# 32 of 416 edge columns fetched by one-hot matrix products in place of indirect transfers

**Profiler page.** One profiled execution on the slowest core, in us unless ns is written; L12 is line 12 of the kernel. 1 busy time (PEld: TensorE's weight loads), 2 busy tenths in 40 slices (PEclk: granted clock), 3 DMA queues, 4 the chain that ended last, 5 costly groups with the idle time before them and its releaser, 6 DMA issues.

```text
span 915.2 us, 8991 instructions
## 1 busy us (share of the span) xinstructions
PE 520.5 (57%) x2429; PEld 368.6 (40%) x2430; DVE 611.5 (67%) x1584; ACT 219.0 (24%) x489; POOL 576.4 (63%) x608
## 2 busy tenths in 40 slices
PE   8857649536760585727700257203996268888850
PEld 8847633213330244313400133102686156666640
DVE  5799963698972895869910997993675943333317
ACT  2305001132111210231100300211346233333324
POOL 1077777777777777777777777724700557777740
PEclk8555556667765565555755575656795589999985
DMA  7199110414411414123411423121181023323339
GB/s 169 29 329 388 34 26 24 148 27 146 154 35 26 146 28 162 26 40 134 162 26 27 141 76 113 26 99 51 30 302 71 0 72 95 97 94 97 96 110 368
DMA packets 46012, 96.70 MB, mean 106 GB/s; under 512 B 16680, under 2 KB 30201, under 8 KB 44570
## 3 DMA queue, kind: packets, MB, share of 16 engines
q1 hardware_dynamic: 21846, 65.38, 19.3%
q0 software_dynamic: 20384, 29.24, 13.4%
q10 hardware_dynamic: 3748, 1.70, 0.7%
HBM read 52.71 MB, written 44.52 MB: 106 GB/s over the span
## 4 chain that ended last, share of the span: by engine, by line
POOL 51%; issue 20%; PE 11%; DVE 11%; DMA 5%; ACT 1%; POOLq 0%; SPq 0%; DVEq 0%; ACTq 0%
POOL edge_buf L537 40%; POOL expert_rows L602 5%; POOL zd_rows L552 3%; POOL xn_grad L590 3%; PE bank L853 2%; PE bank L844 2%; DVE edge_buf L1423 2%; PE bank L1014 2%; PE bank L983 2%; DMA xn_grad<-xn_table,in_row 1%; PE bank L1029 1%; PE bank L1078 1%; DVE acc L1673 1%; DVE acc L1670 1%; DVE xT L1596 1%
## 5 line engine op out<-in xcount | busy, mean ns | idle before, releaser
L537 POOL DMA_INDIRECT edge_buf<-zu_table,src_i x416 | 393.5, 946 | 126.8 <-issue 126.8
L926 PE MATMUL bank<-wkv,xT 128*125 128x512 f32 x100 | 79.5, 938 | 85.6 <-DVE hbuf L1284 84.5
L969 PE MATMUL bank<-w_sb,hbuf 128*125 128x256 f32 x100 | 45.6, 603 | 94.9 <-DVE acc L1301 94.9
L1393 DVE TENSOR_TENSOR zd_buf<-bank,edge_buf 128x512 f32<-128x512 f32 (+1 forms) x54 | 33.6, 666 | 85.6 <-DMA edge_buf<-zu_table,src_i 83.6
L1634 DVE TENSOR_TENSOR zd_buf<-bank,hbuf 128x256 f32<-128x256 f32 x56 | 23.8, 424 | 79.0 <-PE bank L1088 79.0
L1423 DVE TENSOR_TENSOR_SCAN edge_buf<-bank,s_last,edge_buf 128x84 f32<-128x84 f32 (+1 forms) x272 | 74.2, 352 | 0.0
L1352 DVE TENSOR_TENSOR_SCAN zd_buf<-bank,z_last,zd_buf 128x84 f32<-128x84 f32 (+1 forms) x256 | 73.4, 367 | 0.0
L602 POOL DMA_INDIRECT expert_rows<-zd_buf,out_row x56 | 56.9, 1016 | 23.9 <-issue 14.9
L926 PEld LDWEIGHTS bank<-wkv,xT 128*125 128x125 f32 x100 | 25.2, 279 | 109.9 <-DVE hbuf L1284 85.8
L969 PEld LDWEIGHTS bank<-w_sb,hbuf 128*125 128x125 f32 x100 | 26.7, 291 | 104.6 <-DVE acc L1301 98.0
L590 POOL DMA_INDIRECT xn_grad<-xn_table,in_row x56 | 54.9, 980 | 21.3 <-issue 16.1
(11 more groups left out here) (367 smaller groups left out, 1106.3 us busy)
## 6 DMA issues: line engine op xcount, KB each, us to landing
zd_rows<-hbuf SPq DMA_DIRECT2D x1, 13312.0 KB, 47.2
edge_states<-edge_buf SPq DMA_DIRECT2D x4, 3024.0 KB, 10.4
zd_buf<-zd_rows SPq DMA_DIRECT2D x4, 2688.0 KB, 10.0
edge_buf<-zu_table,src_i POOLq DMA_INDIRECT x416, 2.4
edge_buf<-expert_rows SPq DMA_DIRECT2D x4, 1280.0 KB, 9.9
acc<-in_x SPq DMA_DIRECT2D x5, 560.0 KB
xn_table<-edge_buf SPq DMA_DIRECT2D x5, 560.0 KB
out<-acc SPq DMA_DIRECT2D x5, 560.0 KB
```

The source lines that it names most:

```text
L537: gp.indirect_dma_start(out=slot[c % 2][:, j, 0:KR], out_offset=None, in_=zu_dram, in_offset=bass.IndirectOffsetOnAxis(ap=src_i[:, AT[c] + ...
L926: mm(bank[t % 2][0:P, :], xT[:, c, t * P:(t + 1) * P], wkv[:, c, :], start=c == 0, stop=False)
L969: mm(y_psum, hT[:, g % 2, m, u * P:(u + 1) * P], w2_sb[:, m, :], start=m == 0, stop=False)
```

**Starting point.**

| | before |
|---|---|
| median of 3 runs | 917.06 us |
| profiled execution, its time and its span | 917.04 us, 915.2 us |
| PE, DVE, ACT, POOL busy | 57%, 67%, 24%, 63% |
| L537, the 416 transfers of `zs`: busy, idle before | 393.5 us, 126.8 us |
| share of the chain of waits on L537 | 40% |

**Computes.**

```python
xn = layernorm(x)                           # 3125 x 256
ZU = einsum('nd,kdr->knr', xn, U)           # per node 4 heads x 16 = 64 numbers
zs, zd = ZU[:, src, :], ZU[:, dst, :]       # one row of 64 for each end of each edge
logits = (zs * zd).sum(-1) / sqrt(16)
alpha  = exp(logits - seg_max[dst]) / seg_sum[dst]    # softmax over the edges of one target
agg    = segment_sum(alpha * zs, dst)
x = x + relu(gradient step of xn with agg) + mixer(xn)
out = x + moe(layernorm(x))                 # 8 experts, top 2
```

**Change tried.** Chunks 2, 3 and 4 get 72, 72 and 48 columns by transfers; their last 12, 12 and 8 columns, in units of 4 columns (512 edges), are fetched by PE from the table in SBUF. The table is split in three bf16 parts. For each unit and each of 25 tiles of 125 nodes, a matmul of 6-row codes gives 1 where edge and node meet and at most 0 elsewhere, ACT evicts it through Relu as a bf16 one-hot matrix, and two matmuls sum the table's parts into bank 2. At the end of a unit ACT copies the sums, PE joins the parts, and ACT places the rows in `edge_buf`. These 200 steps are placed by a table (`HOT_STEPS`): 75 ahead of the products of chunk 2, 48 behind them and 27 in the fill of chunk 3, 36 and 14 for chunk 4. DVE makes the codes and the split of the table once, after chunk 1 (`split_table`). The products of a chunk wait for its transfers and its placed rows. The mixer's matmuls on PE are interleaved with these steps in the order of the tables; the mixer's tiles use one bank instead of two, and the copy of `same` to PSUM is made chunk by chunk in `fill_rows`.

```diff
-              (1, 0, 0, 0, 0, 1, 1, 1, 1, 1, 0, 0),
-              (2, 1, 1, 1, 0, 1, 1, 1, 1, 1, 0, 0),
-              (2, 2, 2, 2, 0, 1, 1, 0, 0, 0, 0, 0),
+              (1, 0, 1, 1, 0, 1, 1, 1, 1, 1, 0, 0),
+              (1, 1, 1, 1, 0, 1, 1, 1, 1, 1, 0, 0),
+              (2, 1, 1, 1, 0, 1, 1, 1, 1, 0, 0, 0),
...
+UNIT = 4
+HOT_UNITS = (0, 0, 3, 3, 2, 0)
+POOL_COLS = tuple(n - UNIT * u for n, u in zip(SIZES, HOT_UNITS))
...
+HOT_STEPS = [(0,) * 12,
+             (0,) * 12,
+             (0, 10, 10, 55, 0, 0, 8, 8, 8, 8, 8, 8),
+             (7, 7, 7, 6, 0, 0, 6, 6, 6, 6, 6, 6),
+             (4, 4, 3, 3, 0, 0, 0, 0, 0, 0, 0, 0),
+             (0,) * 12]
...
             for c in range(2, C):
                 pool.wait_ge(state_stored[c - 2], 16)
-                gather(c, 0, SIZES[c])
+                gather(c, 0, POOL_COLS[c])
...
+            def copy_sums(u):
+                act.wait_ge(hot_taken, (u + 1) * T)
...
+                sc.activation(hot_sums[:, :], bank[2][:, :], ACT.Copy).then_inc(sums_copied, 1)
...
+            def make_hot(i):
+                u, t = i // T, i % T
+                if i == 0:
+                    keep_nodes()
+                if t == 0:
+                    act.wait_ge(code_turned, u + 1)
+                    sc.activation(unit_code[:, :], hot_bank[i % 2][0:CODE, :], ACT.Copy).then_inc(code_ready, 1)
+                act.wait_ge(code_met, i + 1)
+                if i >= HOT_RING:
+                    act.wait_ge(hot_taken, i - HOT_RING + 1)
+                sc.activation(hot[i % HOT_RING], hot_bank[i % 2][0:P, :], ACT.Relu).then_inc(hot_made, 1)
...
+            def meet_nodes(i):
+                if i >= 2:
+                    pe.wait_ge(hot_made, i - 1)
+                mm(hot_bank[i % 2][0:P, :], node_bits[i % T], unit_code[:, :], start=True, stop=True).then_inc(code_met, 1)
...
+            def pick_rows(i):
+                u, t = i // T, i % T
+                if i == 0:
+                    turn_nodes()
+                if t == 0:
+                    turn_unit(i)
+                    meet_nodes(i)
+                if t < T - 1:
+                    meet_nodes(i + 1)
...
+                pe.wait_ge(hot_made, i + 1)
+                mm(bank[2][:, :], zu_ends[:, t, :], hot[i % HOT_RING], start=t == 0, stop=False, skip_group_check=True)
+                last = mm(bank[2][0:KR, :], zu_mid[:, t, :], hot[i % HOT_RING], start=False, stop=t == T - 1, skip_group_check=True)
+                last.then_inc(hot_taken, 1)
+                if t == T - 1 and last_of_chunk(u):
+                    join_rows(u)
+
+            for c in range(C):
+                for step in range(STEPS):
+                    for u in background_units(c, step):
+                        if u == T:
+                            mix_up(0)
+                            mix_up(1)
+                        elif u > T:
+                            y = u - MIX_UNIT
+                            mix_down(y)
+                            if y % GT == GT - 1 and y // GT + 2 < G:
+                                pe.wait_ge(y_used, y + 1)
+                                mix_up(y // GT + 2)
+                    for i in hot_steps(c, step):
+                        pick_rows(i)
...
+            def split_table():
+                link(v.tensor_copy(zu_ends[:, :, 0:KR], zu_sb[0:P]))
+                link(v.tensor_tensor(zu_rest, zu_sb[0:P], zu_ends[:, :, 0:KR], ALU.subtract))
+                link(v.tensor_copy(zu_mid, zu_rest))
+                link(v.tensor_tensor(zu_ends[:, :, KR:2 * KR], zu_rest, zu_mid, ALU.subtract))
...
             def fill_rows(c):
...
+                link(v.tensor_copy(same_psum[:, 0:n], same[:, cs, 0]))
...
-                dve.wait_ge(zs_in[c], 16 * n)
+                dve.wait_ge(zs_in[c], 16 * POOL_COLS[c])
+                if HOT_UNITS[c]:
+                    dve.wait_ge(rows_placed, sum(HOT_UNITS[:c + 1]))
...
                 edge_chunk(c)
+                if c == HOT_FIRST:
+                    split_table()
```

More of the change, by code:

```diff
@@ L57 @@
               (0, 1, 1, 1, 0, 1, 1, 1, 1, 1, 1, 1),
[3 rows of a table removed]
[3 rows of a table added]
               (0,) * 12]
[L62 to L65, removed]
+UNIT = 4
+HOT_UNITS = (0, 0, 3, 3, 2, 0)
+POOL_COLS = tuple(n - UNIT * u for n, u in zip(SIZES, HOT_UNITS))
+UNITS = sum(HOT_UNITS)
+UNIT_CHUNK = [c for c in range(C) for _ in range(HOT_UNITS[c])]
+UNIT_COL = [POOL_COLS[c] + UNIT * i for c in range(C) for i in range(HOT_UNITS[c])]
+HOT_RING = 3
+CODE = 6
+HOT_FIRST = 1
+MID_T, MID_P = (T - 1) / 2.0, (P - 1) / 2.0
+HOT_STEPS = [(0,) * 12,
+             (0,) * 12,
[3 rows of a table added]
+             (0,) * 12]
 SCATTER_COL = 62
@@ L92, with hot_steps, last_of_chunk @@
 MIX_UNIT = T + 1
+def hot_steps(c, step):
+    first = sum(map(sum, HOT_STEPS[0:c])) + sum(HOT_STEPS[c][:step])
+    return range(first, first + HOT_STEPS[c][step])
+def last_of_chunk(u):
+    return u == UNITS - 1 or UNIT_CHUNK[u + 1] != UNIT_CHUNK[u]
 HALF = ((0, 313), (313, 312))
@@ L218, in build @@
         wmean = sb("wmean", [128, 2, 2 * H])
-        bqkv_row = sb("bqkv_row", [1, 3 * D])
+        hot_space = sb("hot_space", [128, 3 * D])
+        bqkv_row = hot_space[0:1, :]
+        hot = [hot_space[0:P, n * D:(n + 1) * D].bitcast(BF16) for n in range(HOT_RING)]
         bmean = sb("bmean", [1, 2 * H])
-        bias_row = sb("bias_row", [1, 3 * D])
+        sum_space = sb("sum_space", [128, 3 * D])
+        bias_row = sum_space[0:1, :]
+        hot_sums = sum_space[:, 0:2 * D]
+        halves = sum_space[:, 2 * D:2 * D + KR]
+        edge_code = small[:, 2 * CE * K:2 * CE * K + UNITS * UNIT * CODE].rearrange("p (j f) -> p j f", f=CODE)
+        node_at = 2 * CE * K + UNITS * UNIT * CODE
+        node_code = small[0:P, node_at:node_at + T * CODE].rearrange("p (t f) -> p t f", f=CODE)
+        unit_code = sb("unit_code", [CODE, 128 * UNIT], BF16)
         bias_rest = xn_grad[0:1, 0:3 * D]
@@ L278, in build @@
         src_i = sb("src_i", [Q, EP], I32)
[L279 to L286, removed]
+        edge_prep = sb("edge_prep", [Q, 4 * EP])
+        edge_rem = sb("edge_rem", [Q, 2 * EP])
+        rem_f = edge_rem[:, 0:EP]
+        rem_bits = edge_rem[:, EP:2 * EP].bitcast(BF16)
+        quo_b, rem_b = (rem_bits[:, n * EP:(n + 1) * EP].rearrange("p (j a) -> p j a", a=1) for n in range(2))
+        dst_i = edge_prep[:, 0:EP].bitcast(I32)
+        dst_f = edge_prep[:, EP:2 * EP]
+        quo_i = edge_prep[:, 2 * EP:3 * EP].bitcast(I32)
+        quo_f = edge_prep[:, 3 * EP:4 * EP]
+        zu_ends = edge_prep[0:P, :].bitcast(BF16)[:, 0:T * 2 * KR].rearrange("p (t f) -> p t f", f=2 * KR)
+        zu_mid = xn_grad[0:P, :].bitcast(BF16)[:, 0:T * KR].rearrange("p (t f) -> p t f", f=KR)
+        zu_rest = small[0:P, 0:T * KR].rearrange("p (t f) -> p t f", f=KR)
+        fix_f = edge_prep[:, 2 * EP:3 * EP]
         same = sb("same", [Q, EP, 1])
@@ L317, in build @@
         aggT = sb("aggT", [KR, 2, 2 * P])
+        code_bits = [edge_rem[0:CODE, :].bitcast(BF16), aggT[0:CODE, :, :].rearrange("p a n -> p (a n)").bitcast(BF16),
+                     rw_in[0:CODE, :].bitcast(BF16)]
+        node_bits = [code_bits[0][:, t * P:(t + 1) * P] for t in range(13)] \
+            + [code_bits[1][:, t * P:(t + 1) * P] for t in range(8)] + [code_bits[2][:, t * P:(t + 1) * P] for t in range(4)]
+        code_groups = [(code_bits[0], 0, 0, 4), (code_bits[0], 0, 4, 4), (code_bits[0], 0, 8, 4), (code_bits[0], 0, 12, 1),
+                       (code_bits[1], 13, 13, 4), (code_bits[1], 13, 17, 4), (code_bits[2], 21, 21, 4)]
         shift = sb("shift", [P, 1])
@@ L322, in build @@
         zd_piece = [bank[3], bank[7]]
-        same_psum = bank[4][0:Q, 0:EP]
         logit = bank[5][0:Q, 0:CE * K].rearrange("p (k j) -> p k j", k=K)
@@ L326, in build @@
         rescale = bank[6][0:Q, 0:CE * K].rearrange("p (k j) -> p k j", k=K)
+        same_psum = bank[6][0:Q, CE * K:CE * K + CE]
+        hot_bank = [bank[4], bank[1]]
+        near_i = hot_space[:, 0:UNITS * UNIT].bitcast(I32)
+        near_b = hot_space[:, UNITS * UNIT:2 * UNITS * UNIT].bitcast(BF16)[:, 0:UNITS * UNIT]
         iota_psum = bank[7][:, 0:64].bitcast(BF16)
@@ L349, in build @@
         flat_done, last_ready = sem("flat_done"), sem("last_ready")
+        split_ready, node_turned, node_ready = sem("split_ready"), sem("node_turned"), sem("node_ready")
+        code_turned, code_ready, code_met = sem("code_turned"), sem("code_ready"), sem("code_met")
+        hot_made, hot_taken = sem("hot_made"), sem("hot_taken")
+        sums_copied, rows_joined, rows_placed = sem("sums_copied"), sem("rows_joined"), sem("rows_placed")
         state_ready = sem("state_ready")
@@ L469, in store_states @@
                 if c == C - 2:
-                    sp.wait_ge(zs_in[C - 1], 16 * SIZES[C - 1])
+                    sp.wait_ge(zs_in[C - 1], 16 * POOL_COLS[C - 1])
```

(136 more changed lines are left out.)

**After the run.** Slower: a run takes 35.8% more time than it did.

The kernel after the change takes 1243.36 us (median of 4 runs, 1240.63 to 1249.34) against 917.51 us before (median of 4 runs): a ratio of 1.358, 95% interval 1.352 to 1.364, 326 us slower. The profiled execution took 1241.35 us, its span is 1239.6 us.

What follows compares the result with a forecast made beforehand. POOL's transfers were taken to bound the edge stage. Chunk 2 would start near 488 us, the other steps finish near 631, chunks 4 and 5 add 48: edges end near 675 instead of 620, giving 970 us, range 930 to 1,040.

Steps and rivals of the forecast that it cites:

- POOL bounds the stage, and its 40 us turn into waiting: Edge stage: transfers cost 1.25 us a column, 32 fewer take 40 us off POOL, which become waiting.
- The first step near 407 us: Before chunk 2: mixer's factors end near 380 us, then mixer's MLP blocks (18 us) and turning node codes (9 us).
- A step takes 0.9 us: One-hot steps: three matmuls on PE at an estimated 0.3 us each, a higher clock expected with PE kept busy.
- the guess about the clock: PE in the one-hot steps: kept busy, it was expected to get a higher clock than the granted 0.5 to 0.8.
- a case beyond its range: One-hot steps at half the full clock: 1.7 us a step, the time passing 1,050 us; no separate chance given.
- 125 steps and 30 us for five units: After chunk 2 starts near 488 us: remaining steps 113 us, five units' ends 30 us, finishing near 631 us.
- the end of the edges: End of the edge stage: near 675 us instead of 620, about 55 us later, chunks 4 and 5 adding 48.
- What bounds a step: One-hot step: three matmuls on PE at 0.3 us each, 0.9 us; ACT alone pacing at 0.6 us only in the faster case.

**Why the prediction was wrong.**

The direction was right and the size was not: 970 us with a range up to 1,040 us was forecast, 1243 us was measured. The main cause of the measured outcome is PE: 200 one-hot steps stand one after the other in its order ahead of the chunks that wait for their rows, and at a granted clock of 0.50 each takes 1.72 us, 343 us in all, where the kernel is 326 us slower. With one of the three matmuls of each step left out the kernel took 1123.6 us, 120 us less, near the 200 x 0.57 us by which a step got shorter; with all columns fetched by transfers again and no table split, the rest of the change kept, it took 922.8 us, 1.008 of the kernel before.

Point by point:

- **POOL bounds the stage, and its 40 us turn into waiting.** Right. The transfers lost 27 us of busy time, and their idle time went from 127 to 431 us, 314 of it behind the stores of the states of earlier chunks.
- **The first step near 407 us.** It came at 404 us, in part by luck, since errors cancelled. The table split took 13 us (14 were estimated), but chunk 1 ended 7 us earlier than before, so the mixer's factors ended at 371 us, 9 us earlier than forecast; the mixer's eight blocks then took 25 us instead of 18, and the turning of the codes 7 instead of 9.
- **A step takes 0.9 us, because PE, kept busy, would be granted a higher clock.** This is the step that failed. The granted clock stayed at 0.50, the level of 1.2 GHz, in every window of 20 us from 420 to 900 us, also where PE was busy in 20.0 of 20 us. A row of the trace before had a price: a 512-column bf16 matmul took 574 ns there, and three of them are 1.72 us. (That this is the measured step to the digit is luck: after the change the records of the three are 0.61 to 0.67 us long and overlap, and they follow each other every 0.54 to 0.62 us.) I gave them half of that on the guess about the clock; the prediction named 1.7 us a step itself, at half the full clock, as a case beyond its range. The difference, 0.82 us in 200 steps, is 164 us; with it the forecast of 970 us would have been near 1,135, so a second term was missing too.
- **125 steps and 30 us for five units, 143 us from the start of chunk 2 to the last step.** Mis-sized as well: 346 us were measured (551 to 897 us). The steps were 215 of them. The other 131 were not 30, because the mixer's MLP, which ran beside DVE's scans before, now stood in PE's order between the steps, a term that the prediction put at nothing in this stretch: its upper and lower layers took 29 and 49 us of PE there, and PE stood idle 25 us ahead of the lower layer's matmuls for DVE, 12 us of them at the start of each of chunks 2 and 3, while DVE did their products and reduced them. That adds some 100 us to the 164, and the two together are near the 271 us by which the end of the edges was missed (the last states are ready at 946 us, 675 were forecast, 620 were measured before). The forecast's own terms add up to 679 us rather than 675, a slip of 4 us.
- **What bounds a step.** Right in kind: PE. ACT needs 0.60 us for its eviction and is idle 1.12 us of each step. The round trip between the two is not the price: with one matmul less a step fell to 1.15 us.

The groups of PE between 549 and 897 us after the change, from which the second term is read (busy, mean ns, idle time before; L1106 is the third matmul of a step, L1047 the mixer's upper layer, L1058 and L1059 its lower layer):

```profile
L1106 PE MATMUL bank<-hot_space,xn_grad 125*64 125x512 bf16 x125 | 79.5, 636 | 0.0
...
L1058 PE MATMUL bank<-w_sb,hbuf 128*125 128x256 f32 x78 | 40.3, 670 | 25.0 <-DVE acc L1449 25.0
L1047 PE MATMUL bank<-xT,A_sb 128*128 128x313 f32 (+1 forms) x48 | 29.4, 768 | 7.1 <-ACT hbuf L761 5.5 <-DVE acc L1449 1.6
...
L1059 PE MATMUL bank<-eye 3*125 3x256 bf16 x19 | 8.9, 469 | 0.0
```

On the clock, the runs separate two things. With eight dense float32 matmuls put ahead of each unit's steps, behind the joining of the unit before, the granted clock was 0.93 to 0.97 in most of the steps of chunks 2 and 3, a step took 1.01 us at the upper level, and the kernel 1151.5 us. Less the 72.8 us of the added matmuls that is near 1079 us (an estimate), so the clock is about half of the loss. The steps can run at the upper level; they did not come to it by themselves. The Trainium skill, "TensorE: Matmul & The Clock Gate", section "What's actually happening", says of the gate that "activity releases the throttle"; by PE's busy records the trace after the change does not agree for these steps, which PE ran without a pause, 20.0 of 20 us, at 0.50. The granted clock had been 1.00 just before, from 400 to 404 us while PE turned the codes, and was 0.50 from 406 us on. Even at the upper level the change would have lost, by an estimate: at 1.01 us a step the 200 steps are 202 us, against 40 us taken off POOL and some 48 us that DVE had waited before chunks 3 and 4, of which the new order of the mixer had used 26 before chunk 3.

One unit alone, 4 columns by 25 steps laid behind the fill of chunk 3, took 965.9 us, 5.3% more than the kernel before and again near the full price of its steps: the table split and the mixer's blocks had moved the end of that fill from 461 to 501 us, and the waiting in which the steps were to hide was gone. The rows were for chunk 4, yet it was chunk 3 that waited: its transfers were all issued by 505 us, but it began at 549 us, since ACT's copy of its target rows stands behind the steps in ACT's order. That steps in a true gap would cost nothing remains untested.

**What to carry to other kernels.**

Price a step on another engine by the rows of that very stretch, at the clock that the rows show there, and take a hoped-for clock as a case, not as the term of the sum. Then set the whole chain that must end before the waiting consumer (here 75 steps of 1.72 us behind 33 us of other work) against that consumer's idle time, and count what shares the engine's order with it: 40 us less on one engine were bought with 343 us on another. An engine that is idle on average is not idle where the work has to lie, and moving its other work to make room can spend the gap first. On an engine that works in order, work laid ahead of another chunk's copy also delays a chunk that needs nothing of it.

**What the runs showed of the hardware.**

- PE busy without a pause is not PE at its upper clock. Steps of three bf16 matmuls with a weight load each ran 20 us on end at a granted clock of 0.50. In the run with 12 float32 matmuls of 512 columns ahead of each unit, the 25 steps of the first unit, with two blocks of the mixer between them, ran at 1.00. Behind the next burst, stops of 0.68, 1.45 and 0.47 us within 5 us, with little work between them, were followed by the fall to 0.50; after the change, with no burst, stops of 0.67, 0.68 and 0.47 us were. Ahead of the first unit of the run with bursts, stops of 0.67 and 0.47 us were not, and no run here separates what decides.
- The weight loads of these matmuls were not hidden. After the change the loads recorded ahead of the three matmuls are 0.18, 0.10 and 0.13 us, and each begins 0.44 us after the load before it has ended; three loads and three such gaps are 1.73 us, the length of the step. The Trainium skill, "TensorE: Matmul & The Clock Gate", section "Back-to-back issue gap", gives N / 1.2 ns as the gap of isolated matmuls of N columns at the lower level, by which three of 512 would be 1.28 us (an estimate from that page); the trace has 1.72 us, and the difference of 0.44 us is near the 0.41 us of the three loads. At the upper level a step shrank only to 1.01 us, to 0.59 of its time, not to half: there the gaps were 0.23 us, about half, but the loads 0.13, 0.10 and 0.11 us, 0.34 us in all instead of 0.41.
